# Rounding through bytes in a quantised convolution, and an alignment whose entries are summed by TensorE

## What was changed

Alignment: the operation that combined the two flags, the copies of one of them out of PSUM and the scan by multiply and add go away. TensorE now sums, in PSUM, the place's number and the two flags with weights of -256 and -0.5, and VectorE scans by multiply and maximum, where a constant tile of ones with a zero at each row's start resets it. Convolution: x is scaled into bytes and multiplied by its unit on GpSimd; the inner tiles are scaled into bytes by VectorE and cast to bf16 by one operation each, of GpSimd for seven of eight tiles and of ScalarE for the eighth (in the last group ScalarE and VectorE).

```diff
-        falls = st.sb("falls", [P, CH + LAG, W], BF16)
+        falls = st.sb("falls", [P, SLOTS, W], BF16)
         left = st.sb("left", [P, SLOTS, W], BF16)
-        moved = st.sb("moved", [P, SLOTS, W], BF16)
-        left_rows = st.sb("left_rows", [P, 2, HC * N], BF16)
-        back = st.sb("back", [P, 2 * HC, N], BF16)
+        places = st.sb("places", [P, HC, N], BF16)
+        goes_on = st.sb("goes_on", [P, 2, HC, N], BF16)
+        entered = st.sb("entered", [P, 2 * HC, N], BF16)
...
-                pe.wait_ge(compared, c + 2)
+
+
+                pe.wait_ge(compared, c + 1)
                 if c:
                     pe.wait_ge(scanned, c)
-                for ps, flags in ((left_ps, left), (moved_ps, moved)):
-                    for h in range(2):
-                        for s in range(2):
-                            for b in range(2):
+                for b in range(2):
+                    pe.matmul(entry_ps[:, b, :], plus[:, :], places[:, :, :].rearrange("p r j -> p (r j)"),
+                              start=True, stop=False, skip_group_check=True)
+                    for weight, flags in ((minus_far, left), (minus_half, falls)):
+                        for h in range(2):
+                            for s in range(2):
                                 a = c * CH + 2 * HC * b + h + 1 + s * LAG
                                 made = pe.matmul(
-                                    ps[lanes[h], b, :].rearrange("p (r j) -> p r j", r=HC)[:, :, s * W:(s + 1) * W],
-                                    plus[:, s * SEQS:(s + 1) * SEQS], flags[:, a:a + 2 * HC - 1:2, :],
-                                    start=True, stop=True)
-                    made.then_inc(gathered, 1)
+                                    entry_ps[lanes[h], b, :].rearrange("p (r j) -> p r j", r=HC)[
+                                        :, :, s * W:(s + 1) * W],
+                                    weight[:, s * SEQS:(s + 1) * SEQS], flags[:, a:a + 2 * HC - 1:2, :],
+                                    start=False, stop=flags is falls, skip_group_check=True)
+                made.then_inc(gathered, 1)
 
             def differ(c):
                 pe.wait_ge(scanned, c + 1)
...
                     pe.wait_ge(risen, 2 * c)
                 for b in reversed(range(2)):
                     ps = rise_ps[:, b, 0:HC * (N - 1)].rearrange("p (r j) -> p r j", r=HC)
-                    pe.matmul(ps, plus[:, :], back[:, b * HC:(b + 1) * HC, 0:N - 1], start=True, stop=False)
-                    pe.matmul(ps, minus[:, :], back[:, b * HC:(b + 1) * HC, 1:], start=False, stop=True
+                    pe.matmul(ps, plus[:, :], entered[:, b * HC:(b + 1) * HC, 1:], start=True, stop=False)
+                    pe.matmul(ps, minus[:, :], entered[:, b * HC:(b + 1) * HC, 0:N - 1], start=False, stop=True
                               ).then_inc(differed, 1)
 
-
-            pe.wait_ge(compared, 1)
+            pe.wait_ge(consts_made, 1)
...
                     made = act.activation(cost[lanes[1], a:b, 1:], cost[lanes[1], a:b, 1:], ACT.Sqrt)
                 made.then_inc(rooted, 1)
 
-            def copy_left(c, b):
-                act.wait_ge(gathered, 2 * c + 1)
-                if c:
-                    act.wait_ge(scanned, c)
-                act.copy(left_rows[:, b, :], left_ps[:, b, :]).then_inc(copied, 1)
-
             def rises(c, b):
                 act.wait_ge(differed, 2 * c + 2 - b)
                 act.activation(rise[:, (2 * c + b) * HC:(2 * c + b + 1) * HC, 1:],
-                               rise_ps[:, b, 0:HC * (N - 1)].rearrange("p (r j) -> p r j", r=HC), ACT.Copy, bias=1.0
+                               rise_ps[:, b, 0:HC * (N - 1)].rearrange("p (r j) -> p r j", r=HC), ACT.Copy
                                ).then_inc(risen, 1)
 
 
...
+            pool.iota(places[:, :, :], pattern=[[0, HC], [1, N]], base=0, channel_multiplier=0,
+                      allow_small_or_imprecise_dtypes=True)
+            pool.memset(goes_on[:, :, :, 1:], 1.0)
+            pool.memset(goes_on[:, :, :, 0:1], 0.0).then_inc(places_made, 1)
...
         def dve_program(dve):
             def compare(c):
                 a = c * CH
-                f = 0 if not c else LAG
-                dve.tensor_tensor(falls[:, f:, :], cost[:, a + f:a + CH + LAG, 0:W], cost[:, a + f:a + CH + LAG, 1:],
-                                  ALU.is_le)
+                f = a + 1 if not c else a + LAG + 1
                 rows = slice(a + LAG + 1, a + LAG + 1 + CH)
                 p = place(a + LAG)
+                dve.tensor_tensor(falls[:, f:a + LAG + 1 + CH, :], cost[:, f - 1:a + CH + LAG, 0:W],
+                                  cost[:, f - 1:a + CH + LAG, 1:], ALU.is_le)
                 if not c:
                     dve.tensor_tensor(left[:, 1:1 + LAG, :], cost[:, 1:1 + LAG, 0:W],
                                       best[:, place(0):place(0) + LAG, 1:], ALU.is_lt)
-                dve_step(dve, dve.tensor_tensor(left[:, rows, :], cost[:, rows, 0:W], best[:, p:p + CH, 1:], ALU.is_lt))
-
-
-                if not c:
-                    dve.scalar_tensor_tensor(moved[:, 1:1 + LAG, :], falls[:, 0:LAG, :], 0.5, left[:, 1:1 + LAG, :],
-                                             ALU.mult, ALU.max)
-                dve.scalar_tensor_tensor(moved[:, rows, :], falls[:, LAG:, :], 0.5, left[:, rows, :], ALU.mult, ALU.max
-                                         ).then_inc(compared, 1)
+                dve.tensor_tensor(left[:, rows, :], cost[:, rows, 0:W], best[:, p:p + CH, 1:], ALU.is_lt
+                                  ).then_inc(compared, 1)
 
             def trace(c):
-                dve.wait_ge(gathered, 2 * c + 2)
-                dve.wait_ge(copied, 2 * c + 2)
+
+
+                dve.wait_ge(gathered, c + 1)
                 if c:
                     dve.wait_ge(differed, 2 * c)
-                dve.tensor_tensor_scan(back[:, :, :].rearrange("p r j -> p (r j)"),
-                                       left_rows[:, :, :].rearrange("p b n -> p (b n)"),
-                                       moved_ps[:, :, :].rearrange("p b n -> p (b n)"), 0.0, ALU.mult, ALU.add
+                dve.tensor_tensor_scan(entered[:, :, :].rearrange("p r j -> p (r j)"),
+                                       goes_on[:, :, :, :].rearrange("p b r j -> p (b r j)"),
+                                       entry_ps[:, :, :].rearrange("p b n -> p (b n)"), 0.0, ALU.mult, ALU.max
                                        ).then_inc(scanned, 1)
 
-            dve_step(dve, dve.tensor_copy(plus[:, :], ident[:, :]))
-            dve.tensor_scalar(minus[:, :], ident[:, :], -1.0, None, ALU.mult).then_inc(compared, 1)
+            dve.tensor_copy(plus[:, :], ident[:, :])
+            dve.tensor_scalar(minus_half[:, :], ident[:, :], -0.5, None, ALU.mult)
+            dve.tensor_scalar(minus_far[:, :], ident[:, :], -2.0 * N, None, ALU.mult)
+            dve.tensor_scalar(minus[:, :], ident[:, :], -1.0, None, ALU.mult).then_inc(consts_made, 1)
             dve.wait_ge(edges_set, 1)
+            dve.wait_ge(places_made, 1)
...
+        x8 = [st.sb(f"x_whole{i}", [P, GB, DIM], mybir.dt.int8) for i in range(2)]
...
+        h8 = [st.sb(f"h_whole{i}", [P, TILES, GB * TOK], mybir.dt.int8) for i in range(2)]
...
-            return "ACT" if n % TILES in (1, 4) else "POOL"
+            return "ACT" if n % TILES == 4 else "POOL"
...
                 made.then_inc(normed, 1)
 
             def scale_up(g):
-                x = xn[g % 2]
                 act.wait_ge(units_made, g + 1)
-                for i in range(GB):
-                    made = act.activation(x[:, i, :], x[:, i, :], ACT.Copy, scale=q1[:, i:i + 1], bias=ROUND)
+                if g >= 2:
+                    act.wait_ge(quantised, g - 1)
+                for i in range(GB):
+                    made = act.activation(x8[g % 2][:, i, :], xn[g % 2][:, i, :], ACT.Copy, scale=q1[:, i:i + 1])
                 made.then_inc(scaled_up, 1)
...
                 g, m = divmod(n, TILES)
                 act.wait_ge(side_added, n + 1)
                 if g >= 2:
-                    who = rounder(n - 2 * TILES)
-                    act.wait_ge(pool_rounded if who == "POOL" else act_rounded, rounded_by(who, n - 2 * TILES))
+                    act.wait_ge(h_scaled, n - 2 * TILES + 1)
                 act.activation(act_h[g % 2][:, m, :].rearrange("p (b t) -> p b t", b=GB), acc[n % 4][:, :, :],
                                ACT.Silu).then_inc(silu_done, 1)
...
 
             def round_tile(n):
                 g, m = divmod(n, TILES)
-                t = act_h[g % 2][:, m, :]
                 act.wait_ge(h_scaled, n + 1)
-                weights.act_step(act, act.activation(t, t, ACT.Copy, bias=ROUND))
                 if g >= 2:
                     act.wait_ge(out_made, 2 * (g - 1))
-                act.activation(hq[g % 2][:, m, :], t, ACT.Copy, bias=-ROUND).then_inc(act_rounded, 1)
```

(61 more changed lines are left out.)

## The computation

```python
# alignment: per sequence, distances D, dynamic programming, and the path back
R[i, j] = D[i, j] + min(R[i-1, j], R[i, j-1], R[i-1, j-1])
choice = argmin([R[i-1, j-1], R[i-1, j], R[i, j-1]])     # followed from the corner to the origin
expanded[j] += small[i]                                   # for every (i, j) on the path

# convolution network
def act_quant(x):
    scale = 127.0 / clip(max(abs(x), axis=-1), 1e-5)
    return clip(round(x * scale), -128, 127) / scale
h = einsum('bsd,hd->bsh', act_quant(x), weight_quant(w1))   # 256 -> 1024
h = silu(depthwise_conv1d(h, conv_w) + conv_b)              # 3 taps along the tokens
out = einsum('bsd,hd->bsh', act_quant(h), weight_quant(w2)) # 1024 -> 256
```

## Where the time went without the edit

| | us |
|---|---|
| median of 3 runs | 3453.09 (3450.16 to 3454.86) |
| the profiled execution | 3455.32 |
| span of its profile | 3453.6 |

### One profiled run, no edit

One profiled execution on the slowest core, in us unless ns is written; L12 is line 12 of the kernel. 1 busy time (PEld: TensorE's weight loads), 2 busy tenths in 40 slices (PEclk: granted clock), 3 DMA queues, 4 the chain that ended last, 5 costly groups with the idle time before them and its releaser, 6 DMA issues. The chain is left out here.

```text
span 3453.6 us, 63808 instructions
## 1 busy us (share of the span) xinstructions
PE 3082.2 (89%) x23076; PEld 2674.8 (77%) x23076; DVE 2493.4 (72%) x5477; ACT 1830.2 (53%) x4703; POOL 1352.0 (39%) x1116
## 2 busy tenths in 40 slices
PE   6999999999999999999998999999999921277776
PEld 5888888888888888888886888888888810255554
DVE  6666666666666666666666877778787578699997
ACT  5555555555565655555553333333333243399996
POOL 2333333333333333333333333333434200178887
PEclk9999999999999999999998999999999955599998
DMA  4000000000000000000002112121212150001100
GB/s 156 4 8 5 7 7 5 8 4 7 4 8 4 8 4 8 4 7 4 8 1 86 48 55 66 47 69 43 72 43 69 50 92 0 19 26 43 37 31 31
DMA packets 108534, 103.80 MB, mean 30 GB/s; under 512 B 26560, under 2 KB 87488, under 8 KB 108224
## 3 DMA queue, kind: packets, MB, share of 16 engines
q1 hardware_dynamic: 108224, 99.72, 10.1%
HBM read 86.55 MB, written 13.14 MB: 29 GB/s over the span
## 5 line engine op out<-in xcount | busy, mean ns | idle before, releaser
L794 POOL TENSOR_TENSOR attention_prob<-attention_prob,attention_inv_sums 128x1024 f32<-128x1024 f32 x256 | 479.7, 1895 | 399.8 <-DVE attention_inv_sums L652 399.8
L504 ACT ACTIVATE attention_prob<-attention_turns,attention_neg_max 128x256 f32<-128x256 f32 x1024 | 468.5, 482 | 175.2 <-DVE attention_neg_max L643 175.2
L1371 POOL TENSOR_TENSOR experts_hidden_lo<-experts_weighed,experts_hidden_hi 128x512 fp32r<-128x512 f32 x192 | 255.1, 1329 | 532.2 <-ACT experts_hidden_hi L1124 532.2
L659 DVE COPY attention_probT<-attention_turns 128x512 f32<-128x512 f32 x512 | 329.0, 684 | 163.0 <-PE attention_turns L380 162.9
L346 PE MATMUL attention_turns<-kv_hi,wkv 128*128 128x512 f32 x1024 | 374.1, 406 | 0.0
L643 DVE TENSOR_REDUCE attention_neg_max<-attention_turns 128x2 f32<-128x512 f32 x512 | 318.1, 684 | 45.1 <-PE attention_turns L370 44.2
L1124 ACT ACTIVATE experts_hidden_hi<-experts_weighed 128x512 fp32r<-128x512 f32 x192 | 121.4, 632 | 403.8 <-DVE experts_weighed L1261 403.8
L314 PE MATMUL attention_turns<-wkv,kv_hi 128*128 128x512 f32 x1024 | 329.7, 403 | 2.1 <-DVE kv_lo L677 2.1
L495 ACT COPY attention_v<-attention_turns 128x512 f32<-128x512 f32 x256 | 150.1, 586 | 310.6 <-PE attention_turns L314 310.6
L380 PEld LDWEIGHTS attention_turns<-ident,attention_prob 128*128 128x128 f32 x2048 | 240.0, 141 | 36.6 <-POOL attention_prob L794 3.3
L380 PE MATMUL attention_turns<-ident,attention_prob 128*128 128x128 f32 x2048 | 265.9, 273 | 2.8 <-POOL attention_prob L794 2.8
(11 more groups left out here) (283 smaller groups left out, 9083.9 us busy)
## 6 DMA issues: line engine op xcount, KB each, us to landing
experts_spread<-shares SPq DMA_DIRECT2D x256, 128.0 KB, 3.0
attention_ctx<-in_ctx SPq DMA_DIRECT2D x32, 256.0 KB, 2.7
experts_far_ctxT<-in_ctxT SPq DMA_DIRECT2D x32, 256.0 KB, 3.6
weights_ctx<-in_ctx SPq DMA_DIRECT2D x16, 512.0 KB, 3.9
out<-conv_x_out SPq DMA_DIRECT2D x15, 512.0 KB, 2.9
x_all<-in_x SPq DMA_DIRECT2D x7, 1024.0 KB, 9.6
first_x<-norms SPq DMA_DIRECT2D x16, 256.0 KB, 3.1
dist<-experts_far SPq DMA_DIRECT2D x16, 256.0 KB, 2.4
```

Of the source, the lines that this page charges most:

```text
L504: made = act.activation(prob[n % 2][:, h, :], bank_of("s", 2 * n + e)[:, m * 256:(m + 1) * 256], ACT.Exp, bias=neg_max[:, n % 2, 2 * e + m ...
L659: dve.tensor_copy(probT[n % 2][:, 2 * g:2 * g + 2].rearrange("p h t c -> p (h t c)"), bank_of("t", 2 * n + g)[:, :]).then_inc(p_copied, 1)
L794: pool.tensor_tensor(prob[n % 2][:, :, :], prob[n % 2][:, :, :], inv[:, n % 2, :].unsqueeze(2).broadcast_to([P, QH, 2 * TOK]), ALU.mult).t ...
L1371: pool.tensor_tensor(hid_lo[n % 3][:, :], weighed[n % 2], hid_hi[n % 3][:, :].bitcast(F32), ALU.subtract).then_inc(hid_split, 1)
```

## Expected

The prediction took ScalarE, the fullest engine, to bound the convolution. From 3453 us it took 11 for the alignment, 29 for some 16 groups and 3 for the last groups: about 3410 us, 3388 to 3436 in 8 of 10 cases.

## On the chip

The kernel now needs 1.8% less time.

The median went from 3452.01 us (four runs beside it) to 3390.65 us (3386.72 to 3393.21, four runs): a ratio of 0.982, 95% interval 0.9804 to 0.9835, 61.4 us faster.

A forecast was written before the change was run, and what follows sets the result against it.

The forecast's parts named there:

- the largest term: Convolution: ScalarE loses 1.9 us of work per group, saving 1.8 us in each of some 16 groups, 29 us.
- The alignment, 11 us forecast: Alignment: VectorE's chain loses eight flag operations of 1.22 us and 2.3 us of waits for ScalarE's copies; 11 us saved.
- GpSimd is not the limit after the change: Convolution: with cheaper roundings and four added unit operations GpSimd goes from 24.2 to 22.4 us per group, below ScalarE's 23.9.
- What sets a group's length: Convolution: ScalarE stays fullest at 23.9 us, keeps 1.4 us idle, so a group goes from 27.2 to about 25.4 us.
- The number of groups: Convolution: the 1.8 us saved per group was counted for some 16 groups.
- The tail, 3 us forecast: Last groups of the convolution, where roundings lie on the way to the end: 3 us more saved.
- The way to end slower: Convolution: GpSimd's cast costs 1.93 us, unit operations 1.0 each; 30.1 us per group, about 3488 us; chance of slower 0.11.

## Looking back

### Why the prediction was right, and where its sum was off

The main cause of the 61 us is that GpSimd's rounding of a tile takes 0.61 us as a cast from bytes and took 1.93 us as a tensor_scalar. With this put into the kernel before, alone, 3452.95 us became 3416.69, 36 us less; with each cast made three times, so that GpSimd was held 1.8 us again and all else stayed, it was 3454.56 us (3451.24 for the kernel before beside it). The rest is the alignment, 9.3 us by the trace, and about 15 us of the groups (362.2 us with the casts alone, 346.8 in the changed kernel) from the operations that ScalarE and VectorE also lose. Of that the move of VectorE's four multiplications is worth 6 to 9 us; ScalarE's share was not run by itself on top of the casts.

- **Direction and range**: forecast 3410 us, 3388 to 3436, and faster. Measured 3390.65, 2.7 us inside the low end: 61 us gained where 43 were summed. The direction came out, and the width of the range took in the number, though the reason given for the largest term failed, as said below.
- **The alignment, 11 us forecast**: 9.3 us measured. The eight flag operations went as said, 10.1 us with the small one of the first chunk. The wait for ScalarE's copy ahead of the last scan was said to go too (2.3 us), less about one for TensorE's longer sum; in its place came a wait of 3.3 us for that sum, which has two more matmuls of 512 columns per chunk, 0.61 us each. After the last chunk no rows hide it.
- **GpSimd is not the limit after the change**: right; it works 20.2 of 24.0 us per group. The cast was put at 1.0 us and measured 0.61; the unit multiplication at 0.7 us and measured 0.93. The errors offset in part: 7 x 0.61 + 4 x 0.93 = 8.0 us against 9.8 forecast.
- **What sets a group's length**: this step failed. The prediction took ScalarE, the fullest engine (57 of 60 us busy), as the limit of before, and let its idle 1.4 us per group stay. But taking 1.3 us of ScalarE's work per group out of the kernel before, and nothing else, left the groups at 27.3 us and the kernel at 3449.5 us. The idle time points to a loop: once per group ScalarE waits for an addition that GpSimd reaches after 12.4 us of work without a gap, two roundings of 1.93 us in it, and once per group GpSimd waits 3.0 us for ScalarE or VectorE. With the casts alone the group fell to 25.4 us, ScalarE was busy 119.7 of 120 us and hardly waited for GpSimd any more: only then is it the limit. From there the three operations taken off ScalarE and the units moved off VectorE together bring it to 24.0 us. In steady work 3.3 us per group were gained, 1.8 forecast. As an account of ScalarE's time, 2.1 of them are work (25.8 to 23.7 us) and 1.2 vanished idle time (1.5 to 0.3 us). The number of groups was off the other way: the 1.8 us were taken for 16 groups, 29 us, but only eleven run at the steady length, and they gained 35.6 of the 37.7 us between the marks. That this offset part of the error is luck.
- **The tail, 3 us forecast**: 15.2 us measured. The term was mis-sized. In the kernel before GpSimd ran almost without a gap for the 50 us from 3384 to 3435 us, 2.95 us per tile, while the other engines had less and less to do; so nearly every rounding counted in full. With the casts alone this part fell from 87.1 to 71.5 us, and with the casts tripled it was 89.5.
- **The way to end slower** (a cast as dear as the old rounding) did not come; the casts cost a third of the old rounding. The kernel before with tripled casts, as long as the old roundings, took 3454.6 us, so the byte form without the cheap cast would have brought nothing there; the changed kernel with dear casts was not run.
- **The units on GpSimd** (the four multiplications of a group's x by its units): worth about 6 us (8.9 between the marks): with them back on VectorE the changed kernel took 3396.6 us and a group 24.8 us. With one more of eight tiles rounded by ScalarE it took 3394.1 us, a group 24.4 us, and ScalarE had 0.3% idle time left; this last difference is hardly clear of the noise.

The exact make-up of the loop in the kernel before stays open. With ScalarE's rounding in one operation and three of VectorE's four unit multiplications left out, and GpSimd untouched, the group fell from 27.35 to 26.2 us in an uneven pattern (one execution), so GpSimd's roundings are not all of it; as ScalarE's part alone brought nothing, it is VectorE's, or takes both. VectorE was not trimmed alone.

### What to carry to other kernels

In a pipeline over several in-order engines, the busiest engine need not be the limit while it still waits for another one: look at what ends its waits, and at what stands ahead of that operation in the other engine's order. A long operation that nobody needs soon, placed ahead of a short one that others wait for, acts like work on the path; shortening it can pay where shortening the fullest engine's work pays nothing. And the time after the last full group is to be summed by itself, from the timeline of the engine that runs there without gaps.

### What the hardware showed that was not expected

On GpSimd the form of the instruction counted more here than the amount of data. The cast of 128x512 bytes to bf16 took 0.61 us, the addition of two f32 tiles of 128x508 1.09 us, but a tensor_scalar with two operations on 128x512 took 1.93 us, and one with a single multiplication by a per-partition value on only 128x256 took 0.93 us. Per element of the free axis that is 1.2, 2.1, 3.8 and 3.6 ns. Bytes as input are not what makes the cast cheap by themselves, as the last of these reads bytes too; a cast from f32 was not run. The Trainium skill, "GPSIMD Engine Reference", section 4.1, has two-input elementwise work about twice as slow as on VectorE and one-input work at roughly line rate. Beside VectorE's 0.68 us for a 128x512 operation in these traces, the cast (0.61 us) and the addition (1.09 us, 1.6 times) agree with that roughly; the two tensor_scalar forms have one tensor input and do not, and the measurement decides. VectorE made the four unit multiplications in 0.53 us each, GpSimd needs 0.93; the two-operation tensor_scalar on 128x512 took VectorE 0.52 us in the last group of the kernel before, GpSimd 1.93.
VectorE's scaling cost the same with bytes as output as with f32: 0.68 us in both kernels. ScalarE's copy from bytes took 0.64 us in after, and its copy from f32 0.63 in before.
